# A graph network layer on one core: chunks of twelve tiles, column groups for the one-hots, weights after the sums

## What was changed

A chunk has 12 tiles instead of 5, in four groups of three tiles; the edges are padded to 261 chunks a layer. Five tiles of each chunk are picked (three by one-hots of VectorE, two by one-hots of ScalarE) and seven gathered. The targets' one-hots, 32 wide and relative to their group's own base, are stationary in one of four column groups of 32; the products and the source rows (128 + 16 values) stream as the moving operand. A second matmul with a one-hot of places puts the 4 x 32 sums into a window of 128 nodes, and VectorE adds them, still unweighted, to `g_sum` (128 x nodes) and `x_sum` (16 x nodes). The weights are applied to these once per layer. There are 3 slots instead of 5, and one buffer for each kind of pick one-hots instead of one per slot. The split of the source rows into an upper and a lower part for the bias sum goes away. Indices relative to the base now come by DMA from a table in DRAM that is written at the start.

```diff
-TILES = 5
-SLOTS = 5
-WINDOW = 48
-PICKS = [2, 1, 2, 1, 2]
+TILES = 12
+GROUPS = 4
+PER_G = TILES // GROUPS
+GW = 32
+CW = 128
+SLOTS = 3
+TRIPLE = 3
+PAIR = 2
...
-        pick_hots = sb("pick_hots", [P, SLOTS, PICKED * PARTS * P], F32R)
+        hots_a = sb("hots_a", [P, PARTS * TRIPLE * P], F32R)
+        hots_b = sb("hots_b", [P, PARTS * PAIR * P], F32R)
...
TensorE:
-                for t in range(TILES):
-                    mm(feat, z[:, t, :, :].rearrange("p f i -> p (f i)"), hot[:, t, :].bitcast(F32),
-                       start=(t == 0), stop=(t == TILES - 1))
-                for t in range(TILES):
-                    last = mm(bias, h[:, t, :, :].rearrange("p s i -> p (s i)"), hot[:, t, :],
-                              start=(t == 0), stop=(t == TILES - 1))
-            def apply_w(layer, to, feat, bias):
-                mm(to, w_feat[:, layer, :], feat, start=True, stop=False)
-                return mm(to, w_bias[:, layer, :], bias, start=False, stop=True)
+                    for t in range(PER_G):
+                        for g in range(GROUPS):
+                            n = g * PER_G + t
+                            last = mm(ps_g[g * GW:(g + 1) * GW, j, G_IN], onehot[j][:, n, :],
+                                      zx[j][:, n, :, :].rearrange("p f i -> p (f i)"),
+                                      start=(t == 0), stop=(t == PER_G - 1))
+                def place_step(r, j, first):
...
+                    mm(ps_g[:, j, G_FEAT], g_copy[j][:, 0:FD], place_hot[j][:], start=True, stop=True)
+                    mm(ps_g[32:32 + D, j, G_X], g_copy[j][:, FD:ZW], place_hot[j][:],
+                       start=True, stop=True).then_inc(s_agg, 1)
+                def step(r, j, first, last):
+                    then = ahead(r, j, last, 1)
+                    if then:
+                        pick_a_step(*then, first and j + 1 < SLOTS)
+                    sum_step(r, j, first)
+                    if then:
+                        pick_b_step(*then, first and j + 1 < SLOTS)
+                    place_step(r, j, first)
...
+                    mm(apply_bank(b), w_feat[:, layer, :], by_col(g_sum)[:, cols(b), :], start=True, stop=False)
+                    mm(apply_bank(b), w_node[:, layer, :], by_col(node_rows)[:, cols(b), :],
+                       start=False, stop=True).then_inc(s_apply, 1)
...
VectorE:
-                    v.tensor_tensor(
-                        pick_hot[j][:, 0], code_s[j][:, 0:1, :].to_broadcast([ROWS, PARTS, P]),
-                        rowpart[0:ROWS, :].unsqueeze(2).to_broadcast([ROWS, PARTS, P]),
-                        ALU.is_equal).then_inc(s_hot, 1)
+                    for m in range(PARTS):
+                        last = v.tensor_scalar(hot_a[:, m, :], code_s[j][:, 0:TRIPLE * P], rowpart[0:ROWS, m:m + 1],
+                                               None, ALU.is_equal)
...
-                        v.scalar_tensor_tensor(
-                            to[:], iota[:, 0:PART].unsqueeze(1).to_broadcast([P, D, PART]),
-                            rest[:, bass.ds(c, 1), k],
-                            ps_p[:, bank, 0:PART * D].rearrange("p (s d) -> p d s", d=D),
-                            ALU.is_equal, ALU.mult).then_inc(s_masked, 1)
+                    v.tensor_tensor(
+                        to, ps_p[:, banks, 0:PART * D].rearrange("p k (s d) -> p k d s", d=D),
+                        masks[:, ks, :].unsqueeze(2).to_broadcast([P, n, D, PART]), ALU.mult).then_inc(signal, 1)
...
+                    v.tensor_scalar(place_hot[j][:], iota[:, 0:CW], fact_s[j][:, PLACE], None, ALU.is_equal) \
+                        .then_inc(s_place, 1)
...
-                    at = nodes[:, bass.ds(base, WINDOW)]
-                    v.tensor_tensor(at, at, ps_g[0:D, j, G_OUT], ALU.add).then_inc(s_add, 1)
+                    at = g_sum[:, bass.ds(base, CW)]
+                    v.tensor_tensor(at, at, ps_g[:, j, G_FEAT], ALU.add)
+                    at = x_sum[:, bass.ds(base, CW)]
+                    v.tensor_tensor(at, at, ps_g[32:32 + D, j, G_X], ALU.add).then_inc(s_add, 1)
```

More of the change, by code:

```diff
@@ L61, in gnn @@
     COLS = N // ROWS
-    BLOCK = CHUNKS // SLOTS
     ROUNDS = CHUNKS // SLOTS
[L64 to L70, removed]
+    RUNS = CHUNKS * GROUPS
+    EB = 9
+    BLOCK = RUNS // EB
+    BCOLS = 4
+    NB = BCOLS * ROWS
+    NBLOCKS = COLS // BCOLS
+    FURTHER = -(-(N + 1 - GW) // WIDE)
     PART = COLS // PARTS
-    ROWN = ROWS * PARTS
     SPLIT_STEPS = 2 * SPLITS - 1
[L75 to L86, removed]
+    CROWS = 3
+    CBLOCK = CHUNKS // CROWS
+    BANKS = 5
+    FACTS = TILES + PICKED + 1
+    assert ROWS * COLS == N and CHUNKS % SLOTS == 0 and EB * BLOCK == RUNS and BLOCK <= P
+    assert FD == P and PARTS * PART == COLS and PART * D <= 512 and CROWS * CBLOCK == CHUNKS and CBLOCK <= P
     code_table = nc.dram_tensor("code_table", (CHUNKS, PICKED * P), F16, kind="Internal").ap()
+    facts_table = nc.dram_tensor("facts_table", (P, CHUNKS * FACTS), F32, kind="Internal").ap()
     h_table = nc.dram_tensor("h_table", (N, D), F32, kind="Internal").ap()
@@ L245, in further_windows, with cols, group, one @@
+        def cols(b):
+            return slice(b * BCOLS, (b + 1) * BCOLS)
+        def group(g):
+            return slice(g * PER_G, (g + 1) * PER_G)
+        def one(c):
+            return slice(c, c + 1)
+        def apply_bank(b):
+            return ps_p[0:D, b % BANKS, 0:NB]
+        def ends_bank(n):
+            return ps_p[:, n // 4, n % 4 * P:(n % 4 + 1) * P]
+        def further_windows(eng, engine_type, window, run):
             n = nc.values_load(further_i[0:1, 0:1], engines=(engine_type,), min_val=0,
@@ L249, in further_windows, with no_window @@
                 with eng.Fori(0, n) as w:
[L250 removed]
+                    window(w)
                     with eng.Fori(0, CHUNKS) as c:
[L252 removed]
+                        for g in range(GROUPS):
+                            run(w, c, g)
             with eng.Else():
                 eng.nop()
[L256 to L258 removed]
+        def no_window(w):
+            pass
         def taken(eng, s, n):
@@ L352, in _ @@
+            for j in range(SLOTS):
+                load_codes(one(j), j)
+                load_facts(slice(j * FACTS, (j + 1) * FACTS), j)
             for layer in range(LAYERS):
                 done = layer * CHUNKS
-                sp.wait_ge(s_rows, layer + 1 if layer == 0 else 1 + layer * TURNS_OUT)
-                sp.dma_start(rows_of(h_table), h_rows[:]).then_inc(s_table, 16)
-                if layer == 0:
-                    sp.wait_ge(s_code, 1)
-                    sp.dma_start(code_table.rearrange("(b c) e -> b c e", c=CROWS), code[:]).then_inc(s_code_out, 16)
-                    sp.wait_ge(s_code_out, 16)
@@ L389, in one_round @@
-                def one_round(r, half, odd):
-                    for j in range(SLOTS):
-                        step(r, j, odd, False)
-                pairs(sp, 1, ROUNDS - 1, one_round)
-                for j in range(SLOTS):
-                    step(ROUNDS - 1, j, (ROUNDS - 1) % 2, True)
-                def window(w):
-                    pass
-                def chunk(w, c):
-                    taken(sp, w_go_sp, 1)
-                    sp.dma_start(src_s[0][:], src[bass.ds(c, 1)].rearrange("a p t -> (a p) t")).then_inc(w_src, 16)
-                    sp.dma_start(attr_s[0][:], edge_attr[bass.ds(c, 1)].rearrange("a p (t f) -> (a p) t f", t=TILES)).then_inc(w_attr, 16)
@@ new lines, in _ @@
+                sp.wait_ge(s_form, done + CHUNKS)
+                sp.wait_ge(s_place, done + CHUNKS)
+                sp.wait_ge(s_dist, done + CHUNKS)
+                sp.wait_ge(s_hot_a, done + CHUNKS)
+                sp.wait_ge(s_hot_b, done + CHUNKS)
+                sp.wait_ge(s_bases, 1)
+                further_windows(sp, mybir.EngineType.SP, no_window, run)
+                sp.wait_ge(s_whole, layer + 1)
+                if layer < LAYERS - 1:
+                    for j in range(SLOTS):
+                        load_src(one(j), j)
+                        load_attr(one(j), j)
+                        load_codes(one(j), j)
+                        load_facts(slice(j * FACTS, (j + 1) * FACTS), j)
+                else:
+                    sp.dma_start(x_rows, rows_of(x)).then_inc(s_x, 16)
@@ L459, in chunk @@
                     pool.sem_inc(w_rows, 1)
-                pool.wait_ge(s_bases, 1)
                 pool.wait_ge(s_g, done + CHUNKS)
-                further_windows(pool, mybir.EngineType.Pool, Body(lambda w: None, chunk))
+                further_windows(pool, mybir.EngineType.Pool, no_window, run)
+                if layer < LAYERS - 1:
+                    for b in range(NBLOCKS):
+                        pool.wait_ge(s_apply, layer * NBLOCKS + b + 1)
+                        if layer or b:
+                            pool.wait_ge(s_cleared, layer * NBLOCKS + b)
```

(178 more changed lines are left out.)

875 lines of the change are left out of this document (385 added, 490 removed).

## What the kernel has to compute

```python
def _nnconv(x, src, dst, edge_attr, ew, eb, rw, rb):
    W = (edge_attr @ ew + eb).reshape(edge_attr.shape[0], x.shape[1], rw.shape[1])
    xj = x[src]
    msg = jnp.einsum('ei,eio->eo', xj, W)
    agg = jax.ops.segment_sum(msg, dst, num_segments=x.shape[0])
    return agg + x @ rw + rb

h0 = jnp.maximum(_layernorm(x, axis=-1), 0.0)
h = h0
for i in range(2):
    h = jax.nn.relu(_batchnorm(_nnconv(h, src, dst, edge_attr, ...), gamma[i], beta[i]))
h = jax.nn.relu(_nnconv(h, src, dst, edge_attr, ...))
return x + h @ pred_w + pred_b
```

## The kernel as it stood

| what | value |
|---|---|
| time, median of 3 runs | 8737.3 us (8727.5 to 8750.2) |
| profiled execution, its span | 8744.8 us |
| PE (TensorE matmul) busy | 8123.1 us, 93% |
| PEld (TensorE weight load) busy | 7515.9 us, 86% |
| POOL (GpSimd) busy | 6502.3 us, 74% |
| DVE (VectorE) busy | 6312.6 us, 72% |
| ACT (ScalarE) busy | 5781.2 us, 66% |
| chain that ended last | POOL 36%, PE 31%, issue 25%, DMA 4% |

### Its profile

One profiled execution on the slowest core, in us unless ns is written; L12 is line 12 of the kernel. 1 busy time (PEld: TensorE's weight loads), 2 busy tenths in 40 slices (PEclk: granted clock), 3 DMA queues, 4 the chain that ended last, 5 costly groups with the idle time before them and its releaser, 6 DMA issues.

```text
span 8744.8 us, 265110 instructions
## 1 busy us (share of the span) xinstructions
PE 8123.1 (93%) x66305; PEld 7515.9 (86%) x66305; DVE 6312.6 (72%) x15508; ACT 5781.2 (66%) x21874; POOL 6502.3 (74%) x6384
## 2 busy tenths in 40 slices
PE   8999999999999899999999999989999999999998
PEld 6888888888888688888888888869888888888888
DVE  6777777777777577777777777757777777777775
ACT  6666666666666566666666666656666666666665
POOL 5777777777777477777777777757777777777775
PEclk8999999999999799999999999979999999999998
DMA  1111111111111111111111111111111111111111
GB/s 38 23 23 23 23 23 23 23 23 23 23 23 23 18 23 23 23 23 23 23 23 23 23 23 23 23 18 23 23 23 23 23 23 23 23 23 23 23 23 18
DMA packets 989840, 199.85 MB, mean 23 GB/s; under 512 B 746042, under 2 KB 988667, under 8 KB 989670
## 3 DMA queue, kind: packets, MB, share of 16 engines
q1 hardware_dynamic: 785798, 146.72, 8.7%
q0 software_dynamic: 204000, 52.63, 8.2%
HBM read 195.15 MB, written 3.52 MB: 23 GB/s over the span
## 4 chain that ended last, share of the span: by engine, by line
POOL 36%; PE 31%; issue 25%; DMA 4%; DVE 2%; DVEq 1%; POOLq 1%; ACT 0%; ACTq 0%
POOL h_src L430 36%; PE ps_p L539 17%; PE ps_g L498 8%; DMA h_src<-h_table,src_s 4%; PE ps_g L518 1%; PE ps_g L506 1%; PE ps_g L507 1%; PE ps_g L501 1%; DVEq L912 1%; DVE picked L873 1%; PE ps_p L594 1%; PE ps_p L607 1%; POOLq L446 0%; DVE h_parts L894 0%; DVE bn_parts L985 0%
## 5 line engine op out<-in xcount | busy, mean ns | idle before, releaser
L430 POOL DMA_INDIRECT h_src<-h_table,src_s x6375 | 6500.8, 1020 | 2175.6 <-issue 1901.6
L539 PE MATMUL ps_p<-h_split,pick_hots 125*128 125x320 f32 x30000 | 5014.6, 318 | 513.5 <-DVE picked L873 503.8
L539 PEld LDWEIGHTS ps_p<-h_split,pick_hots 125*128 125x128 f32 x30000 | 4426.9, 189 | 768.4 <-DVE picked L873 598.2
L498 PEld LDWEIGHTS ps_g<-onehot,prods 128*128 128x128 f32 x18750 | 2308.1, 192 | 70.6 <-issue 57.5
L498 PE MATMUL ps_g<-onehot,prods 128*128 128x48 f32 x18750 | 2314.5, 271 | 19.5 <-issue 10.8
L658 ACT ACTIVATE onehot<-iota,dst_rel 128x48 fp32r<-128x48 f32 x9375 | 2295.9, 320 | 0.0
L613 ACT ACTIVATE g_feat<-ps_g 128x48 f32<-128x48 f32 x1875 | 387.4, 207 | 2658.5 <-PE ps_g L501 2653.8
L894 DVE CAST h_parts<-h_src 128x80 fp32r<-128x80 f32 x1875 | 426.2, 227 | 1939.3 <-DMA h_src<-h_table,src_s 1587.5
L642 ACT ACTIVATE pick_hots<-code_s,rowpart_neg 125x128 fp32r<-125x128 f16 x5625 | 1763.4, 389 | 75.6 <-issue 75.6
L873 DVE SCALAR_TENSOR_TENSOR picked<-iota,rest,ps_p 128x320 f32<-128x320 f32 x3000 | 1611.1, 537 | 241.1 <-PE ps_p L539 210.0
L819 DVE TENSOR_TENSOR prods<-attr_s,h_src 128x640 f32<-128x640 f32 x1875 | 1522.1, 812 | 0.0
(11 more groups left out here) (77 smaller groups left out, 953.4 us busy)
## 6 DMA issues: line engine op xcount, KB each, us to landing
h_src<-h_table,src_s POOLq DMA_INDIRECT x6375
code_s<-code_table SPq DMA_DIRECT2D x1125, 62.5 KB
attr_s<-in_edge_attr SPq DMA_DIRECT2D x1875, 20.0 KB
src_s<-in_src SPq DMA_DIRECT2D x1875, 2.5 KB, 1.6
code_s<-code_table SPq DMA_DIRECT2D x750, 31.2 KB
h_table<-h_rows SPq DMA_DIRECT2D x3, 781.2 KB
prods<-in_dst SPq DMA_DIRECT2D x1, 1562.5 KB, 6.4
x_rows<-in_x SPq DMA_DIRECT2D x1, 781.2 KB
```

Source lines behind the costliest of these rows:

```text
L430: pool.indirect_dma_start(out=h_src[j][:, t, :], out_offset=None, in_=h_table, in_offset=bass.IndirectOffsetOnAxis(ap=src_s[q][:, t:t + 1] ...
L498: mm(feat, z[:, t, :, :].rearrange("p f i -> p (f i)"), hot[:, t, :].bitcast(F32), start=(t == 0), stop=(t == TILES - 1))
L539: last = mm(ps_p[:, bank, 0:PART * D], pick_hot[j][:, k, m, :], h_split[:, h, m, :], start=(m == 0 and h == 0), stop=(m == PARTS - 1 and h ...
```

## Timing with the edit

Run time went down by 3.4%.

The changed kernel takes 8,438.4 us (median of 4 runs, 8,432.0 to 8,447.8) against 8,732.4 us of the kernel before: a ratio of 0.9663, 95% interval 0.9649 to 0.9677, so 3.4% faster. The profiled execution took 8,441.9 us, its span is 8,440.1 us.

What follows compares the result with a forecast made beforehand. The prediction took TensorE to set the pace: 783 chunks of 10.3 us make 8,065 us, plus 280 us outside the loop and about 100 us for the weights, about 8,440 us; predicted 8,420 us, range 7,850 to 9,350.

Steps and rivals of the forecast that it cites:

- GpSimd is no longer the limit, 9.3 us a chunk: Changed loop: 5,481 gathers at 1.33 us each with issue come to 9.3 us a chunk, no longer the limit.
- TensorE takes 10.3 us a chunk and sets the pace: Changed loop: picks, placing products, sums and waits on TensorE make 10.3 us a chunk, which sets the pace.
- the picks: TensorE in the changed loop: 3.19 us for two tiles, so 8.0 us for the five picked tiles of a chunk.
- the sums: TensorE in the changed loop: 24 records of 144 columns, taken as 1.5 us a chunk, between 0.7 and 2.6 us.
- the placing products: TensorE in the changed loop: two products, four records of at least 0.13 us each, 0.5 us a chunk.
- the 0.3 us of waits: Changed loop: waits of 0.3 us a chunk, included in the 10.3 us.
- the four column groups overlap: Sums on TensorE: 0.7 us a chunk if all four overlap, 2.6 us if they run one after another.
- The strongest way to be slower: Column groups don't overlap and single buffers cost another 0.3 us: 11.7 us a chunk, kernel about 9,540 us.
- VectorE hides, at most 8.8 us a chunk: Changed loop: some 5,000 elements besides 1,920 of one-hots take VectorE at most 8.8 us a chunk, hidden, though tightly.
- Outside the loop 280 + 100 us: Outside the loop: 280 us as in the kernel before, plus about 100 us for weights once per layer, clears hidden.

## Review

### Why the prediction was right on the time and wrong on what sets it

The prediction gave 8,420 us (7,850 to 9,350); the kernel takes 8,438 us instead of 8,732 us. That the time came out to 0.2% is luck: two errors of about 150 us each cancel, and the engine that it named as the limit is the wrong one.

**The main cause.** Before and after, GpSimd's indirect gathers set the pace of the loop. In the kernel before this is read from its rows alone (gathers and their issue fill 1,989 of 2,000 us); for the changed kernel runs show it. The change picks 5 of 12 tiles by TensorE instead of 8 of 25, so gathers fall from 6,375 to 5,481, which at the old 1.337 us each is worth 1,195 us. It can do so because the sums became cheap on TensorE, about 1.5 us instead of 4.0 us for twelve tiles. In the old kernel the same shift of the share (10 of 25 tiles picked) filled TensorE and took 9,155 us. Against the gain stand 586 us, since a gather now costs 1.443 us of the loop, and 304 us more outside the loops; 1,195 - 586 - 304 = 305 us, the difference of the two profiled spans.

**"GpSimd is no longer the limit, 9.3 us a chunk": wrong.** This is the step that failed. It carried the old pace of 1.33 us a gather over to the seven gathers of a chunk. But the product of attributes and rows holds back a gather that is issued under it, and the change made that one instruction 1,766 ns long instead of 812 ns. A gather takes 0.94 us; the one held, one in nearly every chunk, took up to 2.5 us and ended 0.82 us after the product. The chunk takes 10.1 us. With one gather more in place of a pick the kernel took 9,446 us, 1.29 us more a chunk, although TensorE had less to do. With the product's second operand read from PSUM instead of SBUF, at the same length (the attributes left out of the result), the mean gather fell from 1,141 to 956 ns and the kernel took 7,706 us. With the product cut into four instructions, nothing left out, it took 7,705 us, although the four pieces together are longer (4 x 0.55 = 2.2 us): the length of the single instruction is what counts.

**"TensorE takes 10.3 us a chunk and sets the pace": wrong in role and size.** TensorE needs 9.15 us, seen in the kernel with the product in four, where it does set the pace. From the start of one group of records to the start of the next, the picks take 7.64 us against 8.0 us forecast, the sums 0.87 us instead of 1.5 us, the placing products 0.64 us instead of 0.5 us, and the 0.3 us of waits are hardly there. That the four column groups overlap was right: the 24 records of the sums take 0.94 us issued round the groups and 1.75 us issued group after group. The strongest way to be slower, groups that don't overlap, for which it gave 9,540 us, did not occur. The nearest to it that was run is the issue in turn, and that kernel took 8,332 us. Only once the gathers were free did the order cost its 0.79 us a chunk (8,327 against 7,705 us). The Trainium skill ("TensorE: Matmul & The Clock Gate", section "Part 3: Packing small matmuls — row/col tiling") gives 2.38 times for three column tiles of 512 columns. For four of 144 columns the rows of this case show 1.75 / 0.94 = 1.9 times over issuing the groups in turn.

**"VectorE hides, at most 8.8 us a chunk": right.** It is busy for 6,435 us of the three loops, 8.2 us a chunk. What it does to GpSimd was missing.

**"Outside the loop 280 + 100 us": too low.** The time outside the loops is 528 us against 224 us: 45 us more before the first gather, 82 to 83 us more at each of the two changes of layer, 95 us more at the end. The weights once per layer are 25 blocks of 4.71 us, 118 us, at a granted clock of 0.51. The prediction had counted 38 us a layer for them, the time of the old root products once more. But three quarters of the old root products ran while the next layer's gathers were already going: in the first stretch without gathers their records took only 10.2 us. The new blocks all fall into that stretch and their products take 95.7 us there, 85 us more, about what the stretch grew by (82 to 83 us). How the further 45 us at the start divide was not tried.

So a GpSimd taken as too fast and a TensorE taken as too slow gave 10.3 us a chunk for 10.1 us: 8,065 us for the loops, 153 us more than the 7,912 us measured. Outside them 148 us were missing. The two met in a sum of about 8,440 us.

### What to carry to other kernels

Where two engines are nearly full, write down the pace of each after the change, and then ask what the change does to the pace itself: making a chunk larger makes single instructions longer, and here one long VectorE instruction with two SBUF operands delayed the gathers of GpSimd that fell under it. If such an instruction meets gathers on the path that sets the pace, cut it into pieces or take one operand from PSUM; here cutting was worth 8.7%, more than twice the change itself. A time forecast to 0.2% says nothing about the reason: look at which engine's busy and issue time fill the loop.

### What the runs showed of the hardware

A gather of 128 rows takes 0.94 us and 0.30 us of issue, and one that is issued under a VectorE instruction with two SBUF operands ends 0.82 us after that instruction (to within 0.01 us over 99 of them). The same instruction with one operand in PSUM delays none: a gather under it took 0.95 us at most. Which comes first matters: a gather issued 0.02 us before the product, or up to 0.045 us after its start, wasn't delayed, and the product then took up to 1.83 us instead of 1.76 us. A VectorE instruction with a single tensor operand in SBUF and a scalar per partition (125 x 384 fp16, 0.41 us) held gathers too: those took 1.01 us on average and also ended 0.82 us after it. What lets an instruction hold a gather was tried only for the product's second operand.

Twenty-four records of 128 x 144 fp32 with a 32-column stationary operand take 0.94 us, 39 ns each, if they alternate between the four column groups, and 1.75 us, 73 ns each, if six in a row use the same one.
